# Attention items ordered by query halves, pair products spread over four groups, and set-up copies moved to ScalarE

**Trace summary.** One profiled execution on the slowest core, in us unless ns is written; L12 is line 12 of the kernel. 1 busy time (PEld: TensorE's weight loads), 2 busy tenths in 40 slices (PEclk: granted clock), 3 DMA queues, 4 the chain that ended last, 5 costly groups with the idle time before them and its releaser, 6 DMA issues.

```text
span 866.9 us, 16526 instructions
## 1 busy us (share of the span) xinstructions
PE 755.6 (87%) x5200; PEld 298.5 (34%) x5250; DVE 501.7 (58%) x1575; ACT 545.0 (63%) x515; POOL 354.9 (41%) x305
## 2 busy tenths in 40 slices
PE   3389998998998999989999998289999999999992
PEld 1133222222222222222222222135555555555551
DVE  7606466656668547675755478754555555555540
ACT  0358998999998999999999998212222222222220
POOL 6661000330344331142123217256666666766652
PEclk9579999999999999999999999589999999999997
DMA  1030101052103101200110123359999999999973
GB/s 40 1 96 1 39 1 49 13 50 62 38 24 38 50 13 37 74 26 25 49 50 22 30 74 98 89 109 163 158 161 157 163 163 154 168 164 152 159 119 44
DMA packets 141362, 67.72 MB, mean 78 GB/s; under 512 B 114822, under 2 KB 136984, under 8 KB 141294
## 3 DMA queue, kind: packets, MB, share of 16 engines
q1 hardware_dynamic: 125262, 49.33, 28.1%
q0 software_dynamic: 16032, 17.55, 13.7%
HBM read 22.52 MB, written 17.57 MB: 46 GB/s over the span
## 4 chain that ended last, share of the span: by engine, by line
PE 65%; DVE 15%; issue 8%; ACT 7%; another core or an unknown queue 2%; DMA 1%; POOL 0%; SPq 0%; ACTq 0%; DVEq 0%; POOLq 0%
PE PS L1471 19%; PE PS L360 17%; PE PS L1480 11%; PE PS L348 8%; ACT shared L759 7%; PE PS L403 2%; PE PS L380 2%; DVE room L795 1%; PE PS L404 1%; DVE room L789 1%; DVE room L787 1%; PE PS L446 1%; PE PS L387 1%; DVE room L791 1%
## 5 line engine op out<-in xcount | busy, mean ns | idle before, releaser
L759 ACT ACTIVATE shared<-PS 128x1536 f32<-128x1536 f32 x342 | 464.8, 1510 | 39.2 <-PE PS L348 32.7
L360 PE MATMUL PS<-shared,va 128*32 128x512 f32 x2048 | 276.2, 612 | 4.7 <-DVE room L1244 4.3
L638 POOL DMA_INDIRECT slots<-pair_no,room x60 | 59.9, 998 | 352.4 <-DVE room L916 338.6
L1471 PE MATMUL PS<-w_p,room 128*128 x783 | 185.1, 379 | 1.7
L348 PE MATMUL PS<-room,ak 32*128 32x512 bf16 x1024 | 135.6, 390 | 25.3 <-ACT shared L759 19.7
L1521 ACT ACTIVATE shared<-PS 128x512 f32<-128x512 f32 x68 | 40.6, 597 | 162.8 <-PE PS L1471 111.8
L1437 POOL DMA_INDIRECT out<-room,idx_tok x68 | 110.7, 1628 | 67.8 <-ACT room L1526 37.6
L1552 DVE SCALAR_TENSOR_TENSOR shared<-shared,room,PS 128x512 f32<-128x512 f32 x68 | 50.8, 747 | 125.0 <-ACT shared L1521 119.2
L348 PEld LDWEIGHTS PS<-room,ak 32*128 32x128 bf16 x1024 | 33.4, 91 | 220.8 <-ACT shared L759 180.3
L1471 PEld LDWEIGHTS PS<-w_p,room 128*128 128x128 f16 x816 | 79.9, 98 | 83.1 <-issue 0.8
L1480 PE MATMUL PS<-shared,room 128*128 x816 | 101.3, 273 | 8.0 <-issue 6.2
(11 more groups left out here) (279 smaller groups left out, 595.6 us busy)
## 6 DMA issues: line engine op xcount, KB each, us to landing
room<-w SPq DMA_DIRECT2D x24, 512.0 KB, 4.8
xrows<-room SPq DMA_DIRECT2D x16, 258.0 KB, 3.1
out<-room SPq DMA_DIRECT2D x16, 256.0 KB
room<-room SPq DMA_TRANSPOSE x135
room<-xrows,idx_tok POOLq DMA_INDIRECT x68
out<-room,idx_tok POOLq DMA_INDIRECT x68
slots<-pair_no,room POOLq DMA_INDIRECT x60
xT<-xT SPq DMA_DIRECT2D x3, 256.0 KB, 5.9
```

The costliest lines, as they stand in the source:

```text
L360: last = pe.matmul(PS[32 * slot:32 * slot + 32, ACC, :], g.va[:, KT * (grp // HG) + kt, c, :], prob[:, (4 * quad + slot) % (RING * WIDE), ...
L638: pool.indirect_dma_start(g.slots, bass.IndirectOffsetOnAxis(pos_i[:, grp % 2, 2 * k + kk:2 * k + kk + 1].bitcast(U32), 0), g.pair_no[:, t ...
L759: act.activation(prob[:, at:at + n, :].rearrange("p n q -> p (n q)"), PS[:, buf:buf + n, :].rearrange("p c q -> p (c q)"), ACT.Exp).then_i ...
L1471: last = pe.matmul(PS[:, up_bank(k) + half, :], xsT[:, k, 2 * a + c, :], g.w13_p[:, w, c, ds(e, 1), FF * half:FF * half + FF].rearrange("p ...
```

**Starting point.**

| | before |
|---|---|
| time, median of 3 runs | 873.12 us (866.66 to 875.38) |
| time of the profiled execution | 868.7 us |
| its span | 866.9 us |
| TensorE busy | 755.6 us (87%) |
| ScalarE busy | 545.0 us (63%) |
| VectorE busy | 501.7 us (58%) |
| GpSimd busy | 354.9 us (41%) |
| first exponential of an item starts | 37.96 us |
| first 22 us: VectorE busy | 15.32 us |
| 65 to 100 us: ScalarE busy | 30.10 of 35 us |
| 300 to 455 us: ScalarE busy | 151.10 of 155 us |
| mean granted clock of TensorE | 0.952 |

**Computes.**

```python
coeff = softmax(coeff_weight[x])                    # 4 numbers a token
h = einsum('bsn,nd->bsd', coeff, base + lang_bias) * 16 + lang_bias[2] * 0.1
p = layernorm(h) @ Wv.T + bv                        # q = k = v = p, 16 heads of 16
attn = softmax(einsum('bhqd,bhkd->bhqk', p, p) / 4)
h = h + (attn @ p) @ Wo.T + bo
n = layernorm(h)
top, idx = top_k(n @ router, 2); w = softmax(top)
for each token and each of its 2 experts e:
    gate, up = split(n @ w13[e])                    # 2 x 512
    h += w * ((silu(gate) * up) @ w2[e])
```

**Change tried.** Four things. An item's place in a group runs over key tiles first and over the query half last (it ran over the half inside each key tile). Of the 8 pair products, numbers 4 to 7 leave group 0 and are made after quad 0 of group 1, quad 1 of group 2, and quads 12 and 13 of group 3. The keys' rows `kr` stay in SBUF, in a tile shared with `pat` and `bt_ext`, where they were stored in DRAM and read back by the second pass (which runs only for some inputs, not these). And ScalarE makes four set-up copies that VectorE made (`kn`, `kr`, `k1`, `k2`).

```diff
+    PAIRS = {(1, 0): 4, (2, 1): 5, (3, 12): 6, (3, 13): 7}
...
     def place_of(item):
 
-        return item // GITEMS, item % GITEMS // 8, item % 8 // 4, item % 4
+        return item // GITEMS, item % (GITEMS // 2) // 4, item % GITEMS // (GITEMS // 2), item % 4
...
-            sp.wait_ge(kr_copied, 1)
-            sp.dma_start(g.kr_rows, kr[XR0:XC0, :]).then_inc(kr_saved, 16)
             sp.wait_ge(router_copied, 3)
...
             for i, item in enumerate(unit_items(u)):
                 grp, kt, c, slot = place_of(item)
-                if item % GITEMS in (0, 4):
+                if item % (GITEMS // 2) == 0:
                     pe.wait_ge(qf_ready, 2 * grp + 1 + c)
...
         def fold(grp):
...
             if initial and grp == 0:
                 pe.wait_ge(consts_ready, 1)
-                pe.wait_ge(pair_copied, KT)
+            if initial and grp in (0, 1):
+                pe.wait_ge(pair_copied, 5 + grp)
...
         def rank(grp):
...
+            if initial and grp == 2:
+                pe.wait_ge(pair_copied, KT)
...
         def pair_product(k):
             pe.wait_ge(blk_ready, k + 1)
             if k >= 1:
                 pe.wait_ge(pair_copied, k)
-            if k == KT // 2:
+            if k == 4:
                 pe.wait_ge(u_read, 4)
+            if k == 5:
+                pe.wait_ge(xT_copied, 4)
+            if k == 6:
+                pe.wait_ge(u_read, 10)
...
         def after(quad):
...
-                if at in (11, 12, 13, 14):
-                    pair_product(at - 7)
+            if initial and (grp, at) in PAIRS:
+                pair_product(PAIRS[grp, at])
...
     def gpsimd(pool):
...
             pool.wait_ge(qf_ready, 1)
-            pool.wait_ge(kr_saved, 16)
...
         def first_tokens():
             act.wait_ge(dve_out, BC)
             act.activation(g.warm[0:1, 0:1], g.ident[0:1, 0:1], ACT.Exp)
             exponents(0)
+            act.wait_ge(pe_step, 4)
+            act.copy(kn[XR0:XC0], PS[XR0:XC0, 4, :].rearrange("p (h r) -> p r h", h=H)[:, 0:NA]).then_inc(kr_ready, 1)
+            act.copy(g.kr, PS[XR0:XC0, 4, :]).then_inc(kr_copied, 1)
+            act.wait_ge(pe_step, 5)
+            act.copy(k1[:], PS[0:PART, 6, :]).then_inc(k_halved, 1)
+            act.wait_ge(kres_ready, 1)
+            act.copy(k2[:], kres[:]).then_inc(k_halved, 1)
             for half in range(2):
                 act.wait_ge(xT_mm, half + 1)
...
     def vector(dve):
...
-            dve.wait_ge(pe_step, 4)
-            dve.tensor_copy(kn[XR0:XC0], PS[XR0:XC0, 4, :].rearrange("p (h r) -> p r h", h=H)[:, 0:NA]).then_inc(kr_ready, 1)
             tokens_shifted(0)
-            dve.tensor_copy(kr[XR0:XC0, :], PS[XR0:XC0, 4, :]).then_inc(kr_copied, 1)
             tokens_varied(0)
             tokens_normal(0)
+            dve.wait_ge(k_halved, 1)
+            dve.scalar_tensor_tensor(kres[:], k1[:], g.part_c[0:PART, 0:1], PS[0:PART, 6, :], ALU.mult, ALU.add).then_inc(kres_ready, 1)
             tokens_split(0)
-            dve.wait_ge(pe_step, 5)
-            k_rows = PS[0:PART, 6, :]
-            link(dve.tensor_copy(k1[:], k_rows))
-            link(dve.scalar_tensor_tensor(kres[:], k1[:], g.part_c[0:PART, 0:1], k_rows, ALU.mult, ALU.add))
-            link(dve.tensor_copy(k2[:], kres[:]))
+            dve.wait_ge(kres_ready, 1)
+            dve.wait_ge(k_halved, 2)
             dve.scalar_tensor_tensor(g.krb[0:PART, 0, :], k2[:], g.part_c[0:PART, 1:2], kres[:], ALU.mult, ALU.add)
...
-        def pairs_last():
-            for k in range(KT // 2, KT):
-                pair_out(k)
-                if k + 2 < KT:
-                    pair_blocks(k + 2)
+        def pair_after(k):
+            pair_out(k)
+            if k + 2 < KT:
+                pair_blocks(k + 2)
...
         for grp in range(GROUPS):
...
+            if initial and grp in (1, 2):
+                pair_after(3 + grp)
...
             if grp + 1 < GROUPS:
                 query_features(grp + 1, 1)
-            if initial and grp == 0:
-                pairs_last()
+            if initial and grp == 3:
+                pair_after(6)
+                pair_after(7)
...
-        g.kr_rows = nc.dram_tensor("kr_rows", (NA, H * PART), F32, kind="Internal").ap()
...
-        g.woT_s, g.bt_ext, g.bcT = held("woT_s", [P, 2, DE]), held("bt_ext", [NB, DE]), held("bcT", [P, 2, NB])
+        few = held("few", [P, H * PART // 2 + DE])
+        g.kr = few[XR0:XC0, 0:H * PART]
+        g.woT_s, g.bt_ext, g.bcT = held("woT_s", [P, 2, DE]), few[0:NB, H * PART // 2:], held("bcT", [P, 2, NB])
```

More of the change, by code:

```diff
@@ L135, in attention @@
     mod_i, mod_sel, tri_f = early("mod_i", [P, P], I32), early("mod_sel", [P, P]), early("tri_f", [P, P])
-    kn, kr = early("kn", [XC0, NA, H]), early("kr", [XC0, H * PART])
+    kn = early("kn", [XC0, NA, H])
     xtok = late("xtok", [P, KT, QROWS])
@@ L147, in attention @@
     const_ready, gathered = sem("const_ready"), [sem(f"gathered{b}") for b in range(NBATCH)]
-    kr_ready, kq_in, kr_copied, kr_saved = sem("kr_ready"), sem("kq_in"), sem("kr_copied"), sem("kr_saved")
+    kr_ready, kq_in, kr_copied, k_halved = sem("kr_ready"), sem("kq_in"), sem("kr_copied"), sem("k_halved")
+    kres_ready = sem("kres_ready")
     dve_out, pe_step, va_zeroed, xq_set = sem("w_dve_out"), sem("w_pe_step"), sem("va_zeroed"), sem("xq_set")
@@ L317, in sync @@
             sp.wait_ge(heads_in, 16 * (NBATCH - 1))
-            sp.wait_ge(kr_saved, 16)
         for k in range(2):
@@ L1273, in row_maxima @@
     u_s, rmax = tmp("u_s", [P, HG, 4, P]), tmp("rmax", [P, NT, H])
-    kr = tmp("rm_kr", [XC0, H * PART])
-    kr_back = sem("rm_kr_back")
     zeroed, replicated, u_mm, u_copied = sem("rm_zeroed"), sem("rm_replicated"), sem("rm_u_mm"), sem("rm_u_copied")
@@ L1283, in sync @@
             sp.dma_start(xTr[32 * k:32 * k + NA, :], g.xT[XR0:XC0, 0:T]).then_inc(replicated, 16)
-        sp.dma_start(kr[XR0:XC0, :], g.kr_rows).then_inc(kr_back, 16)
         sp.wait_ge(replicated, 64)
-        sp.wait_ge(kr_back, 16)
     def vector(dve):
@@ L1332, in tensor @@
         pe.wait_ge(replicated, 64)
-        pe.wait_ge(kr_back, 16)
         with pe.Fori(0, NBATCH) as b:
@@ L1339, in tensor @@
                 for k in range(HG):
-                    last = pe.matmul(PS[:, 0, P * k:P * k + P], kr[XR0:XC0, P * k:P * k + P], xtile[XR0:XC0, 0, :],
+                    last = pe.matmul(PS[:, 0, P * k:P * k + P], g.kr[:, P * k:P * k + P], xtile[XR0:XC0, 0, :],
                                      start=True, stop=True)
@@ L1613, in tower @@
         g.xT = held("xT", [QROWS, T])
-        g.woT_s, g.bt_ext, g.bcT = held("woT_s", [P, 2, DE]), held("bt_ext", [NB, DE]), held("bcT", [P, 2, NB])
+        few = held("few", [P, H * PART // 2 + DE])
+        g.kr = few[XR0:XC0, 0:H * PART]
+        g.woT_s, g.bt_ext, g.bcT = held("woT_s", [P, 2, DE]), few[0:NB, H * PART // 2:], held("bcT", [P, 2, NB])
         g.rt_s, g.bo_col, g.bo_s = held("rt_s", [P, 2, E]), held("bo_col_s", [P, 2]), held("bo_s", [1, D])
         g.m_rep, g.j_mask = held("m_rep", [P, H, NA]), held("j_mask", [P, 2, NJ])
-        g.krb, g.pat, g.xq = held("krb", [P, 2, H * PART], BF16), held("pat", [H, H * PART], BF16), held("xq", [P, T], BF16)
+        g.krb, g.pat, g.xq = held("krb", [P, 2, H * PART], BF16), few[0:H, 0:H * PART // 2].bitcast(BF16), held("xq", [P, T], BF16)
         g.ak = held("ak", [P, T], BF16)
```

**Forecast.** ScalarE was taken to bound the attention half, with 39.2 us idle ahead of its exponentials. Set-up 0.3, order 1.3 and pair products 2.8 minus 1.5 gave 2.9 us off 873.1: 870.0 us, between 863.5 and 876.5 us.

**Effect.** Run time went up by 0.94%.

| | before | after |
|---|---|---|
| time, median of 11 runs each | 873.12 us (866.66 to 876.30) | 880.81 us (876.50 to 884.44) |
| ratio after / before, 95% interval | | 1.0094 (1.0064 to 1.0123) |
| time of the profiled execution | 868.7 us | 884.5 us |
| its span | 866.9 us | 882.7 us |
| TensorE busy | 755.6 us | 764.5 us |

The change made the kernel 0.9% slower. The two profiled executions lie 15.8 us apart, twice the 7.7 us between the medians, so sizes read from this pair can be large; the spans of second traces of both kernels, further down, lie 5.1 us apart.

A forecast was written before the change was run, and what follows sets the result against it.

The forecast's parts named there:

- the store of the rows to DRAM and the waits for it release nothing late: Set-up: dropping the keys' rows' store to DRAM and its waits was given no gain or cost.
- the price of the four moved pair products: Attention groups 0 to 3: 2.8 us of ScalarE idle time saved in group 0, 1.5 us charged for waits in later groups.
- The order by halves: Start of attention: the second exponential no longer waits for the second query half's features, saving 1.29 us of idle time.
- The hole that ends near 50.5 us: Start of attention: 5.73 us idle at 50.57 us, releaser unnamed, left as it is; it may swallow the new order's gain.
- The set-up copies: Set-up before the first exponential: copies leave VectorE, but own scores wait mostly for TensorE; 0.3 us gained.
- is not touched and only starts earlier: Expert half, after the attention: unchanged by the edit and merely begun sooner; no term in the sum.
- The strongest case to the other side: Groups 1 to 3: copies hold folding back behind in-order queues, each at the 2 us scale, eating all gains: 877 us.

**Why the prediction was wrong.**

The prediction was 870.0 us, 0.79 for no change beyond 1%, range 863.5 to 876.5 us. It came to 880.81 us, ratio 1.0094: within 1%, as it called likeliest, but slower instead of faster, and above the range. The 1% was right by luck: a cost that the prediction did not have happened to be as small as that.

**Main cause: a pause around the end of the fourth group of the attention, which the change made longer, and the half clock behind it.** Around 176 to 187 us the work of TensorE is done, but VectorE and ScalarE get its signal microseconds late, and TensorE then runs at half clock for a while. With ScalarE's 342 exponentials counted from 0, those from 85 to 92 take 17.6 us in both traces of the changed kernel against 10.2 and 13.3 us in two traces of before, a loss of 4.3 to 7.4 us; the medians differ by 7.7 us. Two parts of the change that share no line each bring about the whole cost. With the keys' rows kept in SBUF alone, without their store to DRAM, the ratio was 1.0111 and those exponentials took 19.1 us; with the store put back beside it the ratio was 1.0002, at 13.6 us, though on another chip. With everything but the moved pair products it was 1.0088. With the pair products moved alone it was 1.0099, and its pause came a few exponentials earlier. Together they cost 1.0094 to 1.0119, no more than either. In 11 traces of nine different kernels, exponentials 80 to 92 take 16.9 to 20.3 us where the time is the old one and 25.8 to 26.8 us where it is longer. This is agreement between traces and times; that the pause is the cause is not shown by a run that removes it. What makes it long, and why the lack of a 10 KB store, issued at 19.6 us, would do so, is not settled: with 128 instructions without effect, added to TensorE's list in the set-up, the exponentials from 85 to 92 took 19.5 us. TensorE's clock fell to half after or during the idle stretch: in the changed kernel TensorE is idle from 182.6 to 186.6 us, and its clock is at half from 185.3 to 198.9 us. The Trainium skill, "TensorE: Matmul & The Clock Gate" (HAM oscillation — how this bites in real kernels), describes such a fall: a wait between bursts of matmuls brings the rate back to half, and the next burst starts slow. The trace agrees: the granted clock is 0.66 in 182 to 192 us and 0.65 in the next 10 us.

**The step that failed first: "the store of the rows to DRAM and the waits for it release nothing late".** As a reading of waits it was true. As a price, zero, it was the dearest mistake: keeping the rows in SBUF without the store, alone, cost 1.1%. Nothing in the profile before said so, and a reader of it could at most have given "small moves elsewhere shift a stall" a higher chance: the first trace of before already had 5.73 us with the releaser "remote" at 50.57 us, an unexplained stall whose length nothing in the program fixed.

**The step mis-sized: the price of the four moved pair products.** The prediction took 2.8 us off for group 0 and put 1.5 us on for groups 1 to 3. Of the three idle times that it added up to 2.8 us (0.57, 0.95 and 1.26 us), only the first two stood at products that left; the third lies behind the last of them, where TensorE waited 1.34 us for VectorE to turn out the sums of group 0, and 0.82 us of it stayed. In the trace, with the one product of group 1 back, exponentials 16 to 32 took 22.9 instead of 25.1 us, a gain of 2.2 us. The product of group 2 cost 1.3 us, and the two of group 3 cost 2.5 us: they stand behind the second query product, so TensorE waits 1.01 us for VectorE's features (L801), and ScalarE idles 1.26 and 0.96 us. Locally the move is a loss of 1.6 us instead of a gain of 1.3 us. That was visible before: ScalarE is kept from idling there by only one spare unit of scores, and each product is 1.1 us of TensorE in any group. So this term alone turns the sum from a gain into a loss, since the gains of the other terms did not come through. By itself a loss of 1.6 us is 0.2% of the time; that the kernel took 0.99% more with this part alone is not to be had from these local costs.

**The order by halves: right mechanism, no gain.** The 1.29 us between the first and the second exponential went, as forecast. The hole that ends near 50.5 us took it, which the prediction named as a possibility and yet left out of its sum. With the order changed alone the ratio was 1.0008, and exponential 4 started only 0.8 us earlier where exponential 1 was 1.9 us earlier.

**The set-up copies: 0.3 us forecast, nothing measured.** With them alone the ratio was 0.9987 (0.9954 to 1.0019). VectorE is spared the copies, but its 0.73 us step now delays the tokens' split and with it TensorE, so it waits 2.32 us for the own scores, 0.39 us before. The first exponential started at 38.29 and 37.53 us in two traces of the changed kernel, and at 37.96 and 37.99 us in two of before.

**The expert half "is not touched and only starts earlier".** It started later; it took 2.4 us more in the first pair of traces and 1.2 us more in the second. No run isolates this.

**The strongest case to the other side** was given as in-order queues holding the folding back in groups 1 to 3, at 877 us. The folding was not what held: none of its products (L380) stands waiting for VectorE in the trace of the changed kernel. The moved products themselves cost 3.8 us there, and the pause cost more.

**What to carry to other kernels.**

A change that takes work away far from the bottleneck has no cost only as far as the program is concerned: with idle times released by nothing the profile can name, re-time the kernel for every part alone, and put the unexplained stall into the range. When two disjoint parts each cost as much as the whole, stop adding up local costs and look for one event that both switch on; a ruler of equal work items (here the exponentials) finds it in one table. And moving a 1.1 us product out of a crowded stretch pays only where the destination has slack for the queue it stands in, not where the engine's busy share looks lower: the product moved to 86.73 us, where TensorE had waited 1.34 us, cost nothing, while the other three cost 1.3 us each.

**What the runs showed of the hardware.**

- Work recorded as done by TensorE was seen by the other engines up to 8.0 us late: in the changed kernel products done at 182.2 and 182.6 us released VectorE at 185.86 and ScalarE at 185.92 us, and with the keys' rows kept in SBUF alone one done at 177.8 us released VectorE at 185.82 us. The changed kernel shows this in both traces, the kernel before in one of two. Where it occurs it lies near exponentials 82 to 92, and with the set-up prolonged by 20 us it moved along with the program.
- Single DMA packets were slow there in ten of the eleven traces, the longest data packet taking 4.0 to 6.5 us. In the eleventh, with the pair products moved alone, none took over 2.1 us and the DMA share was 0.00 in 172 to 182 us, yet TensorE stood idle for 5.6 us; so slow packets do not always come with the pause.
- TensorE's program arrives in 16 KB packets, in the loop about 17 us apart, and in each trace one packet starts 24.2 to 30.4 us after the one before, near the place of the pause (at 184 to 193 us, and at 210 us with the 128 added instructions); so it does in the first trace of before, which has no pause. The Trainium skill, "Runtime: NRT & Kernel Launch" (Instruction fetch mechanics), says that the sequencer fetches its program in blocks of 16 KiB, 256 instructions, by a DMA queue of its own, and that crossing a block is mostly hidden. The block's size agrees with the trace (16,384 bytes). After 128 more instructions that do nothing, TensorE stood for 24.11 us before the transposes. For 11.6 us of this the tokens were not ready (until 27.9 us); the other 12.5 us are not hidden, and what held it there is not settled.
- A fall of the clock to a mixture of half and full in 140 to 158 us (0.81 in the changed kernel, 0.81 with the copies alone, 0.72 with the keys' rows in SBUF and the store put back, 1.00 in both traces of before) came without a common change in the program. Two of these kernels measured 0.9987 and 1.0002, and three slower ones (the keys' rows in SBUF alone, everything but the moved pair products, and the 128 added instructions) had 1.00 there, so by itself it doesn't decide the time.
